# One pass instead of two for the norm in a ternary feed-forward stage, with the mean square taken from the variance

## What was changed

There is no `xn` any more: mean, `rstd` and the reciprocal of the root of the mean square are applied in one pass, straight from `x` to `xr`. The mean square is computed as variance times `rstd` squared, on GpSimd, instead of by ScalarE's squares. VectorE's statistics stay behind row 0; the scales and two of the four tiles come behind row 4, the other two behind row 5. GpSimd's `rms` moves from row 4 to row 3, so that `norm` of the next sequence, `hidden_rms` of the one before and `rms` of the next follow rows 1, 2 and 3. The load of a later `x` waits for `xr` instead of `xn`.

```diff
-    NORM_WITH = [0, 2, 5]
+    STATS_AT, APPLY_AT = 0, [4, 5]
...
-                    wait_alone(sp, alone_sp, xn_done.sem, xn_done.at(s, TT))
+                    wait_alone(sp, alone_sp, xr_done.sem, xr_done.at(s, TT))
...
             def rms(s):
-                wait_alone(pool, alone_pool, x_sq_done.sem, x_sq_done.at(s, TT))
-                pool.tensor_scalar(x_ms[:, :], x_sq[:, :], 1.0 / D, None, ALU.mult).then_inc(x_ms_done.sem, 1)
+                wait(pool, rstd_done, s, 1)
+                pool.tensor_tensor(rstd_sq[:, :], rstd[:, :], rstd[:, :], ALU.mult).then_inc(rstd_squared.sem, 1)
+                wait(pool, rstd_squared, s, 1)
+                pool.tensor_tensor(x_ms[:, :], moments[:, :, 1], rstd_sq[:, :], ALU.mult).then_inc(x_ms_done.sem, 1)
                 wait(pool, x_ms_done, s, 1)
                 pool.tensor_tensor(x_rms[:, :], x_ms[:, :], half[:, :], ALU.pow).then_inc(x_rms_done.sem, 1)
...
+                    if k == 3 and not last:
+                        rms(s + 1)
                     if k == 2 and not first:
                         hidden_rms(s - 1)
-                    if k == 4 and not last:
-                        rms(s + 1)
...
-            def squares(s):
-                for t in range(TT):
-                    wait(act, xn_done, s, t + 1)
-                    if t:
-                        wait(act, x_sq_done, s, t)
-                    act.activation(square_work[:, :], xn[:, t, :], ACT.Square,
-                                   accum_out=x_sq[:, t:t + 1]).then_inc(x_sq_done.sem, 1)
...
-                    if k == 3 and not last:
-                        squares(s + 1)
...
-                if n == 1:
-                    wait(dve, rstd_done, s, 1)
-                    for t in range(TT):
-                        dve.tensor_scalar(xn[:, t, :], x[:, slot, t, :], moments[:, t, 0:1], rstd[:, t:t + 1],
-                                          ALU.subtract, ALU.mult).then_inc(xn_done.sem, 1)
-                if n == 2:
...
-                    for t in range(TT):
-                        dve.tensor_scalar(xr[:, t, :], xn[:, t, :], x_scale[:, t:t + 1], None,
-                                          ALU.mult).then_inc(xr_done.sem, 1)
+            def norm_scale(s):
+                wait(dve, x_rms_done, s, 1)
+                dve.tensor_scalar(x_rms_eps[:, :], x_rms[:, :], RMS_EPS, None, ALU.add).then_inc(x_scale_part.sem, 1)
+                wait(dve, x_scale_part, s, 1)
+                dve.reciprocal(x_scale[:, :], x_rms_eps[:, :]).then_inc(x_scale_part.sem, 1)
+                wait(dve, x_scale_part, s, 2)
+                dve.tensor_tensor(scale[:, :], x_scale[:, :], rstd[:, :], ALU.mult).then_inc(x_scale_part.sem, 1)
+
+            def norm_apply(s, slot, tiles):
+                wait(dve, x_scale_part, s, 3)
+                for t in tiles:
+                    dve.tensor_scalar(xr[:, t, :], x[:, slot, t, :], moments[:, t, 0:1], scale[:, t:t + 1],
+                                      ALU.subtract, ALU.mult).then_inc(xr_done.sem, 1)
...
-                    if k in NORM_WITH and not last:
-                        norm_part(s + 1, 1 - slot, NORM_WITH.index(k))
+                    if k == STATS_AT and not last:
+                        norm_stats(s + 1, 1 - slot)
+                    if k in APPLY_AT and not last:
+                        n = APPLY_AT.index(k)
+                        if n == 0:
+                            norm_scale(s + 1)
+                        norm_apply(s + 1, 1 - slot, range(2 * n, 2 * n + 2))
```

## What the kernel has to compute

```python
def _layernorm(x, axis=-1, eps=1e-05):
    m = jnp.mean(x, axis=axis, keepdims=True)
    v = jnp.var(x, axis=axis, keepdims=True)
    return (x - m) / jnp.sqrt(v + eps)

def _ternary_linear(x, w):                     # EPS = 1e-08
    alpha = jnp.mean(jnp.abs(w))
    w_t = jnp.sign(w) * (jnp.abs(w) > 0.5 * alpha).astype(w.dtype)
    w_q = w + jax.lax.stop_gradient(w_t - w)
    d = x.shape[-1]
    rms = jnp.sqrt(jnp.sum(x * x, axis=-1, keepdims=True)) / jnp.sqrt(jnp.asarray(d, x.dtype))
    x_norm = x / (rms + EPS)
    return jnp.einsum('bsd,fd->bsf', x_norm, w_q)
...
h = jax.nn.gelu(_ternary_linear(x, w_up), approximate=False)
return _ternary_linear(h, w_down)
...
h = h + _L0_ffn_ref(_layernorm(h, axis=-1), L0_ffn_w_up, L0_ffn_w_down)
```

## The kernel as it stood

| what | value |
|---|---|
| median of 3 runs | 4103.97 us (4101.28 to 4111.83) |
| profiled execution's own time | 4114.01 us |
| its span | 4112.2 us |
| TensorE busy in the span | 3571.6 us (87%) |
| ternary stage | about 1385 to 1810 us of the span |
| in 1600 to 1650 us: TensorE, VectorE, ScalarE, GpSimd busy | 39.61, 37.52, 33.62, 28.38 us of 50 |
| granted TensorE clock in that stretch | 0.93 |
| `hid_lo` on VectorE, mean of 62 in 1500 to 1700 us | 886 ns |
| `x_scale` reciprocal on VectorE, mean there | 178 ns |

### Profiler output for the unedited kernel

The page is one execution under the profiler, slowest core; times in us unless marked ns, Lnnn a source line. Parts: engine busy times, 40 slices in busy tenths (PEclk is TensorE's granted clock), DMA queues, the critical chain, the costliest instruction groups (busy, mean ns, idle before and its releaser), DMA issues. The chain is left out here.

```text
span 4112.2 us, 63970 instructions
## 1 busy us (share of the span) xinstructions
PE 3571.6 (87%) x23104; PEld 2797.8 (68%) x23167; DVE 2346.8 (57%) x5740; ACT 2198.5 (53%) x3862; POOL 2003.9 (49%) x1855
## 2 busy tenths in 40 slices
PE   6699999996878577758999999999999599999998
PEld 5355555564666466646777777777777488888887
DVE  2577777774676577754444554445544577345554
ACT  1355565564666466655555455555555244456564
POOL 4667776750333255533334433344333455727775
PEclk9799999998999799978999999999999799999999
DMA  3455555552222111120000000000000343534442
GB/s 72 99 116 125 117 119 119 121 111 75 67 77 72 52 42 42 42 67 9 11 11 21 11 11 11 11 21 11 11 11 8 114 145 110 64 106 150 161 142 86
DMA packets 191474, 285.27 MB, mean 69 GB/s; under 512 B 24929, under 2 KB 172456, under 8 KB 182456
## 3 DMA queue, kind: packets, MB, share of 16 engines
q1 hardware_dynamic: 173800, 211.84, 20.7%
q0 software_dynamic: 17360, 69.34, 5.5%
HBM read 189.32 MB, written 93.39 MB: 69 GB/s over the span
## 5 line engine op out<-in xcount | busy, mean ns | idle before, releaser
L717 DVE CUSTOM_DVE_ANT_0 att_masked<-att_ps_s,att_mask_wide 128x512 f32<-128x512 f32 (+3 forms) x1024 | 453.3, 484 | 136.8 <-PE att_ps_s L835 109.9
L595 ACT ACTIVATE att_weights<-att_ps_t 128x512 f32<-128x512 f32 x640 | 365.4, 598 | 203.0 <-PE att_ps_t L852 202.3
L2806 ACT ACTIVATE moe_hid<-moe_ps_hid,moe_b_col 128x512 f32<-128x512 f32 x264 | 181.6, 688 | 307.4 <-PE moe_ps_hid L85 304.8
L83 PE MATMUL moe_ps_out<-moe_w_hi,moe_hid_hi 128*128 128x256 f32 x1056 | 302.9, 287 | 31.1 <-DVE moe_hid_lo L2921 31.0
L2921 DVE TENSOR_TENSOR moe_hid_lo<-moe_hid,moe_hid_hi 128x512 fp32r<-128x512 f32 x264 | 197.6, 754 | 188.9 <-ACT moe_hid_hi L2809 188.4
L85 PE MATMUL moe_ps_out<-moe_w_hi,moe_hid_lo 128*128 128x256 f32 x1056 | 299.3, 283 | 0.0
L84 PE MATMUL moe_ps_out<-moe_w_lo,moe_hid_hi 128*128 128x256 f32 x1056 | 298.6, 283 | 0.4 <-issue 0.4
L850 PE MATMUL att_ps_t<-att_q_rows,att_k_rows 98*128 98x512 bf16 (+3 forms) x1024 | 278.3, 311 | 1.2 <-ACT att_weights L595 1.2
L835 PE MATMUL att_ps_s<-att_k_rows,att_q_rows 96*128 96x512 bf16 (+3 forms) x1024 | 255.3, 312 | 18.4 <-DMA att_k_rows<-att_heads 15.3
L1929 POOL TENSOR_TENSOR ssm_a_tri_hi<-ssm_triangles,ssm_a_hi 128x512 fp32r<-128x512 f32 x128 | 142.7, 1115 | 241.0 <-DVE ssm_a_lo L2190 151.8
L1420 POOL TENSOR_TENSOR ffn_sq_acc<-ffn_sq_acc,ffn_hid_sq 128x512 f32<-128x512 f32 x112 | 156.6, 1399 | 184.5 <-ACT ffn_hid_sq L1475 181.8
(11 more groups left out here) (396 smaller groups left out, 11269.1 us busy)
## 6 DMA issues: line engine op xcount, KB each, us to landing
att_heads<-att_head_split SPq DMA_DIRECT2D x64, 384.0 KB, 2.5
att_k_rows<-att_heads SPq DMA_DIRECT2D x192, 128.0 KB
att_q_rows<-att_heads SPq DMA_DIRECT2D x32, 384.0 KB, 4.6
h<-att_h SPq DMA_DIRECT2D x16, 512.0 KB, 6.0
att_q_rows<-att_heads SPq DMA_DIRECT2D x32, 256.0 KB, 5.5
attended<-att_xb SPq DMA_DIRECT2D x16, 512.0 KB, 2.9
mlp_x<-attended SPq DMA_DIRECT2D x16, 512.0 KB, 3.8
mlp_res<-h SPq DMA_DIRECT2D x16, 512.0 KB, 4.8
```

The costliest lines, as they stand in the source:

```text
L83: pe.matmul(out, w_hi, x_hi, start=first, stop=False, skip_group_check=shared_bank)
L595: act.activation(weights[:, n % PT_SLOTS, :], ps_t[:, n % BANKS_T, :], ACT.Exp).then_inc(exp_done, 1)
L717: done = dve.tensor_tensor_reduce(masked[:, n % 3, at:at + size], bank[:, at:at + size], mask_wide[:, SEQ - size:SEQ], 1.0, -3.0e38, ALU.a ...
L2806: act.activation(hid[:, h % RING, :], ps_hid[:, h % RING, :], ACT.Relu, bias=b1_col[:, n % 3, k:k + 1])
```

## A guess before measuring

No engine was taken as full: a chain over VectorE, GpSimd, ScalarE and TensorE bounds each sequence. Earlier `xr` 14 us, less `hid_lo` queueing 6 and the start 2 sum to about 22 us saved: 4082 us, range 4054 to 4100.

## On the chip

New time over old: 0.9953, so close to no change.

The changed kernel takes 4084.43 us (median of 5 runs, 4078.9 to 4088.51), against 4103.97 us before: 0.9953 of the time, 95% interval 0.9942 to 0.9964, or 19.5 us less.

A forecast was written before the change was run, and what follows sets the result against it.

The forecast's parts named there:

- That `xr` ends earlier: Last normalised tile before TensorE's transposes: ready at 1578.2 instead of 1579.15, 0.95 us earlier per sequence, 14 us over 15.
- the sum: Whole kernel: earlier `xr` 14 us, less `hid_lo` queueing 6 us and the first sequence's start 2 us, about 22 us saved.
- less queueing: TensorE's wait for `hid_lo`, 15.8 us over 23 waits: may give back some 0.4 us per sequence, 6 us.
- GpSimd's three roots in a row take over as the limit: GpSimd behind rows 1 to 3: its roots become the limit, the next sequence's root ending at 1573.3 us.
- The scales and the pass, 4.9 us: VectorE after the root: epsilon 1.25, reciprocal and multiply about 0.4, pass 2.35, `hid_lo` between its halves about 0.9 us.
- Most of the 3 us saved on VectorE turns into waiting there.: VectorE per sequence: most of the 3 us saved becomes waiting, as GpSimd's roots set the limit.
- The start, some 2 us: First sequence's serial start: loses a VectorE pass and ScalarE's squares, some 2 us.
- The slower rival: VectorE waits for GpSimd's late root at row 4, delaying two `hid_lo`: about 1 us per sequence, 4119 us; slower 0.07.

## Review

### Why the prediction came true, and which of its steps did not

(Row k is one of the 8 steps of 128 hidden features in a sequence; the root is that of the next sequence's mean square, unless said otherwise; times within a sequence count from its statistics. `xr` is the normalised input, which TensorE transposes; `hid_lo` is VectorE's part of a row's hidden values, which TensorE multiplies. What is told of the trace comes from one profiled execution of each kernel.)

The main cause of the faster time is that ScalarE's squares are gone from the chain in front of the root. With that alone in the kernel before, both VectorE passes and the root's place kept, the time fell from 4103.2 to 4068.25 us (ratio 0.9902, interval 0.9885 to 0.9918). In the kernel before, the squares waited for the first pass and held ScalarE's work on row 4 back; GpSimd waited 1.33 us for that row's square before the accumulation that stands ahead of the root. Without the squares the root came 1.2 us earlier per sequence, and the last tile of `xr` no longer met the accumulation of row 7, which had cost 1.0 us in two sequences of three. Over the 13 middle sequences the time of one fell from 26.04 to 23.56 us on average: 1.93 of that up to the end of `xr` (18.24 to 16.31) and 0.55 behind it (7.80 to 7.25), where TensorE no longer ran at its lower clock. The rest of the change, one pass instead of two with its new places, gives some 0.5% back: the whole change measures 0.9953 (0.9942 to 0.9964), 4084.43 us. The one pass with the squares still in the chain was not run.

- **The time.** 4082 us were predicted, in a range of 4054 to 4100, and 4084.43 measured. That `xr` ends earlier was set at 0.95 us per sequence, 14 us in all. It was 0.96 (17.54 to 16.58 us) in the 5 of 15 sequences of the kernel before that ran like the one used for the sum, 2.0 in 9 others and 2.35 in the first, some 25 us. The sum came out close partly by luck: this term was too small, and the 6 us set for less queueing did not come.
- **"GpSimd's three roots in a row take over as the limit", with the next sequence's root at 1573.3 us.** This step failed for the root it named. It was dated 11.7 us after the statistics and came at 10.2, as its two small products took 0.2 us each and not 0.56, the root 1.02 and not 1.32, and the accumulation ahead of them 1.30 and not 1.88. VectorE did not wait for it. It waited 2.2 us per sequence for the root of the sequence before, finished that sequence and came to the scales at 11.9 us: the date of the sum, from another cause. With the root put back one row it came 1.9 us later, and the time, 4089.33 us (ratio 0.9958), could not be told from that of the change.
- **The scales and the pass, 4.9 us.** They took 4.7 (11.9 to 16.6 us), with terms that cancel: the pass 1.47 us where 2.35 were set, reciprocal and product 1.35 where 0.4 were set. VectorE works there beside three accumulations of GpSimd, and the small operations that start in one end with it: the 128x4 product takes 1.17 us, and 0.16 where it falls behind the accumulations.
- **"Most of the 3 us saved on VectorE turns into waiting there."** Right. A second pass put back as dead work cost about 6 us (4090.42 us, ratio 0.9969, 0.9960 to 0.9979) for 35 us of work over 15 sequences.
- **Some 0.4 us per sequence from less queueing of `hid_lo`.** Wrong in sign: TensorE's wait for it rose from 15.8 to 37.6 us in 200 us, more than its wait for `xr` fell (16.6 to none), since the `hid_lo` of rows 4 and 5 now come behind the finish and between the scales and the pass. From the end of `xr` to the next statistics the changed kernel lost 1.6 us over 14 sequences. What stood in for this term is the last tile of `xr`, which no longer meets the accumulation of row 7 (3.08 us for the pass in 10 of 15 sequences before, 2.08 in the others).
- **The start, some 2 us.** From the first statistics to the first transposes it fell from 9.5 to 7.2 us.
- **The slower rival** (VectorE waits for the root at row 4 and holds the next `hid_lo` back) has its second half in the trace, and it is a price inside the gain: the `hid_lo` of row 5 is held back by the split pass. With the pass whole behind row 5 the time is 4075.75 us (ratio 0.9926, 0.9909 to 0.9942), and with the product left out 4074.1 us (0.9917, 0.9900 to 0.9933). Each wins back half or more of what separates the change from the kernel that only lost its squares. In both, `xr` ends within 0.4 us of where it was: what is taken off one operation is lost in the next until GpSimd's last accumulation is over. With the whole pass behind row 5 the gain lies behind `xr`: the stretch from there to the next statistics is 7.2 us in every sequence but the first, where the change takes 7.55 in 9 of 14, and 8.2 to 8.85 in the 5 where TensorE runs some of it at its lower clock. Without the product `xr` ends 0.33 us earlier, of 0.49 us gained per sequence.

ScalarE's load as such was not the price in the new order: the squares put back as work for nobody left 4079.71 us (0.9938, 0.9921 to 0.9954). Whether they would cost nothing in the old order too, if they did not wait for the first pass, was not tried. By the trace the give-back of the change, 0.87 us per sequence over the same 13, is 0.27 from a later `xr`, and about 0.3 each from the longer stretch behind it and from the lower clock there. How it divides between the split pass, the product and the root's earlier row, and whether these add up, stays open; the row alone could not be told from zero.

On work side by side, the Trainium skill ("SBUF — State Buffer", section "Who interferes with whom") says that a VectorE operation with two SBUF inputs, and one such as `tensor_scalar` in a 2-port mode, contends with GpSimd's reads of SBUF for a shared pair of ports, and that the one that comes second is blocked until the other is done. The trace agrees: the product, which starts at 1577.32 us, ends at 1578.49, and GpSimd's last accumulation ends at 1578.47.

### What to carry to other kernels

When a preparation is passed between engines, look for the queue it stands in on each: the squares (four at 0.42 and 0.19 us, 2.4 us in all) stood on ScalarE in front of the row whose square GpSimd needed before the root. With the same work back, but waiting for no one, the changed kernel was no slower (4079.71 us). Before moving an engine's small operations ahead of its bulk work, see which bulk work they push together, and who must work beside it then. And try the parts of a change one by one: here one part alone was worth more than the whole.

### What was not expected

- A chain of small VectorE operations beside back-to-back GpSimd accumulations moves on by about one operation per accumulation: 1.25 and 1.17 us for 128x4 operations that take 0.17 and 0.16 us alone. Making one of them cheaper, or dropping it, lets the next one pay.
- On GpSimd a 128x4 multiply of two tiles took 0.20 us, the 128x4 operation with a constant that it replaces 0.56 us, and a root of the same size 1.02 to 1.47 us.
- In the kernel before, the sequences in which `xr` met no accumulation were the shorter ones, 24.8 us against 26.3 to 27.1, and had TensorE at its lower clock just before (in one of them the products of rows 4, 5 and 7 from 1574.7 to 1578 us: 0.42 and 0.63 us a matmul, where the longer sequences show 0.28 and 0.39). Row 7 came late there, and its accumulation too late to hold the last tile of `xr`. The longer ones had their products at the lower clock behind `xr`, from 19.6 us on.
- Where TensorE's lower clock falls counts for more here than how often. In the changed kernel three sequences with products at it only between 12.4 and 15.0 us, ahead of the end of `xr`, took 24.1 us like those with none; the five with some behind `xr` took 24.8 to 25.5. With the pass whole behind row 5 nearly every sequence has products at it only ahead of the end of `xr`, and at a granted clock of 0.93 (1412 to 1740 us) that kernel is faster than the change at 0.95. No run holds the clock fixed, so what it cost in the kernel before is not shown by itself.
